# Self-attention in periods of two head pairs, with transposes in the score banks, and two norms with more banks

## The chip, the cores and the metric

One core of a Trainium2 chip runs the whole program in one launch. The metric is device time in microseconds; times before are of three runs. TensorE (PE) multiplies, VectorE (DVE) and ScalarE (ACT) work on SBUF and PSUM, GpSimd (POOL) on SBUF, SyncE (SP) issues the DMAs. The program splits PSUM into eight banks of 512 float32 columns. Everything is float32; PE takes an ordinary float32 matmul as two instructions, a transpose as one.

## The reference

A stack on 16 sequences of 256 tokens, width 128: four mamba layers, an RMS norm, then seven stages: cross-attention, self-attention, cross-attention, feed-forward, self-attention, cross-attention, feed-forward. What the change touches:

```
h = rmsnorm(h, final_norm_w)                          # behind mamba

h = layer_norm(x, g1, b1)                             # a self-attention stage, 16 heads of 64
q, k, v = h @ wq, h @ wk, h @ wv
p = softmax(q @ k.T * 64 ** -0.5)                     # 256 x 256 a head and sequence
x = (p @ v) @ wo + x

h = layer_norm(x, g3, b3)                             # a feed-forward stage
a, gate = split(h @ w_ff + b_ff)                      # 2 x 512 columns
x = (a * gelu(gate)) @ w_out + b_out + x
```

## The kernel before

`hT` holds all tokens in SBUF, features on partitions. Each stage is a block in which every engine runs its own list in order; semaphores tie the lists together. No planner is there: the order on an engine is the order in which its function issues.

Self-attention (`SelfAttention.run`) works on one sequence ("batch") after another and inside it on eight pairs of heads. `batches` writes out the first and last batch and loops over two at a time between them. For a pair, PE does `qk_mm` (q and k of 128 features into bank `W[0]`, L1013), `scores` (64 rows of the array for each head of the pair, into `S[0]`, `S[1]`, L1033), `trans` (four transposes a head into `T[0]`, `T[1]`, L1044), `pv` (64 columns of the array for each head, into `O`, L1055) and `out_mm` (L1064). A batch also has four `v_mm` (L1023) and two matmuls of the norm, `centred` and `var` (L1069, L1073), all in `W[1]`. The steps of a pair are staggered: in step p PE issues scores of pair p+1, transposes of p, output of p-2, q/k of p+3, pv of p-1. DVE takes the maximum (`maximum`, L1205), the reciprocal (L1211) and the transposed copy (`pt_ev`, L1216); ACT the exponentials with their sums (`expo`, L1148) and copies of q/k (L1133), values (L1139) and output (L1154); POOL divides (L1254). The norm of the next batch goes through ACT and DVE beside it (`square`, `rsqrt`, `scaled`, `shift`, L1128).

`FeedForward.run` first norms all eight blocks of two sequences: `centred(m)` into one of four banks, `square`, `var` (two banks), `rsqrt` (Ln and Exp), `scaled`, `shifted`. PE issues three centred matmuls, then in turn `centred(m + 3)` and `var(m)`; `centred` waits until the block four before it was scaled. Only then do `up`, GELU, `gated` and `down` run. `final_norm` does eight blocks, one at a time, in one bank, in a loop.

Of the kernel before, what the change touches and what calls it, by code (L numbers as in the profile page):

```python
# [5 lines left out]
F32 = mybir.dt.float32  # L6
F32R = mybir.dt.float32r
BF16 = mybir.dt.bfloat16
ALU = mybir.AluOpType
# [3 lines left out]
P = 128  # L13
# [933 lines left out]
class SelfAttention:  # L947
# [3 lines left out]
    def __init__(self, nc, ps, sem, hT, ident, centre, ones_mean, eps):  # L951
        self.nc, self.ps, self.hT, self.ident = nc, ps, hT, ident
        self.centre, self.ones_mean, self.eps = centre, ones_mean, eps
        self.sem = {k: sem("s_" + k) for k in (
            "wq", "xc_mm", "sqx", "var_mm", "lnv", "rstd", "hn0", "hn",
            "qk_mm", "qk_ev", "v_mm", "v_ev", "s_mm", "mx", "ex", "rec", "pn",
            "t_mm", "pt_ev", "pv_mm", "o_ev", "out_mm", "res")}

    def run(self, index, w, vecs, has_bias, next_loads):
        nc, ps, s, hT, ident = self.nc, self.ps, self.sem, self.hT, self.ident  # L960
        n0 = index * NB
        PAIRS = HEADS // 2
        NV = 2 * NT
        AHEAD = 3
        with ExitStack() as ctx:
# [3 lines left out]
            sqx = sb("sqx", [P, SEQ], F32)  # L969
            lnv = sb("lnv", [P, SEQ], F32)  # L970
# [3 lines left out]
            QK = [sb(f"QK{i}", [P, 2, SEQ], F32) for i in range(AHEAD + 1)]  # L974
            V = [sb(f"V{q}", [P, NT, INNER], F32) for q in range(2)]
            pb = [sb(f"pb{i}", [P, NT, SEQ], F32) for i in range(4)]
            pT = [sb(f"pT{i}", [P, NT, SEQ], F32) for i in range(4)]
            OT = [sb(f"OT{i}", [P, SEQ], F32) for i in range(2)]
            nmx = [sb(f"nmx{i}", [P, NT], F32) for i in range(4)]
            sm = [sb(f"sm{i}", [P, NT], F32) for i in range(4)]  # L980
            rc = [sb(f"rc{i}", [P, NT], F32) for i in range(4)]
            S, T, W, O, OUT = [ps(0), ps(1)], [ps(2), ps(3)], [ps(4), ps(5)], ps(6), ps(7)

            def slot(p, e):
                return 2 * (p % 2) + e

            def after(eng, semaphore, value):

                if not (isinstance(value, int) and value <= 0):
                    eng.wait_ge(semaphore, value)  # L990

            def each(n, p, first, last, todo):

                if p < 0 and not first:
                    todo(n - 1, p + PAIRS)
                elif 0 <= p < PAIRS:
                    todo(n, p)
                elif p >= PAIRS and not last:
                    todo(n + 1, p - PAIRS)

            with nc.Block() as block:
# [5 lines left out]
                def _(pe):  # L1007
                    def qk_mm(n, q, p):
                        after(pe, s["qk_ev"], n * PAIRS + p)
                        if p == 0:  # L1010
                            pe.wait_ge(s["hn"], n + 1)
                        for i, x in enumerate(("q", "k")):
                            mm = pe.matmul(W[0][:, i * SEQ:(i + 1) * SEQ], w[x][:, p * P:(p + 1) * P], hn[q][:],  # L1013
                                           start=True, stop=True)
                        mm.then_inc(s["qk_mm"], 1)

                    def v_mm(n, q, i):
                        t, f = i // 2, i % 2
                        if i:
                            pe.wait_ge(s["v_ev"], n * NV + i)  # L1020
                        else:
                            pe.wait_ge(s["hn"], n + 1)
                        pe.matmul(W[1][:], hn[q][:, t * P:(t + 1) * P], w["v"][:, f * 512:(f + 1) * 512],  # L1023
                                  start=True, stop=True).then_inc(s["v_mm"], 1)

                    def scores(n, p):
                        pe.wait_ge(s["qk_ev"], n * PAIRS + (p + 1))
                        after(pe, s["ex"], (n * PAIRS + p) * 4)
                        qk = QK[p % (AHEAD + 1)]
                        for t in range(NT):  # L1030
                            for e in range(2):
                                at = slice(DH * e, DH * e + DH)
                                mm = pe.matmul(S[e][:, t * SEQ:(t + 1) * SEQ], qk[at, 0, t * P:(t + 1) * P],  # L1033
                                               qk[at, 1, :], start=True, stop=True)
                                if t == NT - 1:
                                    mm.then_inc(s["s_mm"], 1)

                    def trans(n, p):
                        after(pe, s["pt_ev"], n * HEADS + 2 * p)
                        for e in range(2):  # L1040
                            pe.wait_ge(s["pn"], n * HEADS + (2 * p + e + 1))
                            for k in range(NT):
                                for t in range(NT):
                                    mm = pe.transpose(T[e][:, k * SEQ + t * P:k * SEQ + (t + 1) * P],  # L1044
                                                      pb[slot(p, e)][:, t, k * P:(k + 1) * P], ident[:])
                            mm.then_inc(s["t_mm"], 1)

                    def pv(n, q, p):
                        if p == 0:
                            pe.wait_ge(s["v_ev"], n * NV + NV)  # L1050
                        after(pe, s["o_ev"], n * PAIRS + p)
                        pe.wait_ge(s["pt_ev"], n * HEADS + (2 * p + 2))
                        for k in range(NT):
                            for e in range(2):
                                mm = pe.matmul(O[DH * e:DH * e + DH, :SEQ],  # L1055
                                               V[q][:, k, p * P + DH * e:p * P + DH * e + DH],
                                               pT[slot(p, e)][:, k, :], start=(k == 0), stop=(k == NT - 1))
                        mm.then_inc(s["pv_mm"], 1)

                    def out_mm(n, p):  # L1060
                        pe.wait_ge(s["o_ev"], n * PAIRS + (p + 1))
                        if p == 0:
                            after(pe, s["res"], n)
                        pe.matmul(OUT[:, :SEQ], w["o"][:, p, :], OT[p % 2][:], start=(p == 0),  # L1064
                                  stop=(p == PAIRS - 1)).then_inc(s["out_mm"], 1)

                    def centred(n, b):
                        after(pe, s["v_ev"], n * NV)
                        pe.matmul(W[1][:, :SEQ], self.centre[:], x_of(hT, b), start=True, stop=True).then_inc(s["xc_mm"], 1)  # L1069

                    def var(n):
                        pe.wait_ge(s["sqx"], n + 1)
                        pe.matmul(W[1][:, SEQ:], self.ones_mean[:], sqx[:], start=True, stop=True).then_inc(s["var_mm"], 1)  # L1073

                    def prologue(n, q):
                        centred(n, 0)
                        var(n)
                        pe.wait_ge(s["wq"], index + 1)
                        for p in range(AHEAD):
                            qk_mm(n, q, p)  # L1080
                            if p == 0:
                                scores(n, 0)
                        for i in range(NV):
                            v_mm(n, q, i)

                    def step(n, b, q, first, last):
                        for p in range(PAIRS):
                            each(n, p + 1, first, last, scores)
                            if p == 1 and not last:
                                centred(n + 1, b + 1)  # L1090
                            if p == 2 and not last:
                                var(n + 1)
                            trans(n, p)
                            if p >= 2 or not first:
                                each(n, p - 2, first, last, out_mm)
                            each(n, p + AHEAD, first, last, lambda m, r: qk_mm(m, q if r >= AHEAD else 1 - q, r))
                            each(n, p - 1, first, last, lambda m, r: pv(m, q if r < PAIRS - 1 else 1 - q, r))
                            if p >= 4 and not last:
                                v_mm(n + 1, 1 - q, p - 4)
                        if last:  # L1100
                            out_mm(n, PAIRS - 2)
                            pv(n, q, PAIRS - 1)
                            out_mm(n, PAIRS - 1)

                    pe.wait_ge(w["sem"], w["count"])
                    batches(pe, n0, prologue, step)

                @block.scalar
                def _(act):
                    a = nc.scalar.activation  # L1110

                    def square(n):
                        act.wait_ge(s["xc_mm"], n + 1)
# [591 lines left out]
```

## Time and profile before

| | |
|---|---|
| median of 3 runs | 4944.16 us (4940.16 to 4946.38) |
| the profiled execution | 4947.0 us; span from first to last instruction 4945.2 us, mean granted clock 0.945 |
| busy, share of the span | PE 88%, PEld (weight loads, beside PE) 55%, DVE 73%, ACT 63%, POOL 60% |

A busy PE is not a PE at its peak, since matmuls are pipelined; starts are exact, ends are modelled. The page's slices of the span, in tenths (9 is 90% or more); PEclk is the granted TensorE clock:

```
PE   6888888888888888777776989999999899999998
DVE  4999998998999999999995655555565355555563
ACT  5666666666666666677774556666654366666553
POOL 4888888888888888888883334444332044344330
PEclk8999999999999999999997999999999999999999
```

Mamba runs until 2649 us, the final norm to 2684; self-attention is the stage from 2921 to 3584 and that from 3932 to 4595; the FF stages start at 3816 and 4828.

### The profile page before, as it was taken

The page shows a single profiled execution, that of the slowest core. Times are in us where ns is not written, and L with a number is a line of the kernel's source. Part 1 is how long each engine was busy: PE and PEld are TensorE (multiplying, and loading weights), DVE is VectorE, ACT ScalarE, POOL GpSimd, SP SyncE. Part 2 cuts the span into 40 slices and gives each one's busy share as a digit, 9 for nine tenths or more (in the row PEclk, how much of TensorE's full clock was granted, in tenths as well). Part 3 has the DMA queues.
Part 4 walks back from the last instruction along what each step waited for, and adds up shares of the span by engine and source line. Part 5 has one row for each costly group of instructions (what it writes and reads, how often), then busy time and mean ns, then how long its engine had stood idle before and what let it go on. Part 6 is the DMA issues. An engine that isn't in the chain of part 4 may idle for free. (4 is left out here: it accounts for less than half of the span.)

```text
span 4945.2 us, 64084 instructions
## 1 busy us (share of the span) xinstructions
PE 4332.3 (88%) x18792; PEld 2735.3 (55%) x18792; DVE 3596.4 (73%) x4593; ACT 3099.7 (63%) x7020; POOL 2954.7 (60%) x2190
## 2 busy tenths in 40 slices
PE   6888888888888888777776989999999899999998
PEld 3545555555544554555554666666666366666663
DVE  4999998998999999999995655555565355555563
ACT  5666666666666666677774556666654366666553
POOL 4888888888888888888883334344332044344330
PEclk8999999999999999999997999999999999999999
DMA  4333334333333333333331000000000000000000
GB/s 150 132 130 129 129 129 137 129 132 129 130 137 130 132 129 129 130 138 140 136 139 37 0 15 1 0 1 0 1 7 17 15 1 0 0 0 0 7 0 17
DMA packets 88464, 360.94 MB, mean 73 GB/s; under 512 B 11424, under 2 KB 18496, under 8 KB 88224
## 3 DMA queue, kind: packets, MB, share of 16 engines
q1 hardware_dynamic: 88224, 358.23, 20.4%
q8 instruction: 90, 1.47, 0.1%
q14 instruction: 150, 1.23, 0.1%
HBM read 353.47 MB, written 4.72 MB: 72 GB/s over the span
## 5 line engine op out<-in xcount | busy, mean ns | idle before, releaser
L242 PE MATMUL banks<-st,ident 128*128 128x320 f32 (+1 forms) x4096 | 1336.2, 462 | 483.2 <-POOL st L558 265.7
L550 POOL TENSOR_TENSOR dbu<-dtx,Bb 128x640 f32<-128x640 f32 x1024 | 1554.5, 1547 | 0.1
L382 ACT ACTIVATE banks<-dt,aneg 128x320 f32<-128x320 f32 x2048 | 1000.2, 521 | 527.9 <-DVE st L474 515.7
L242 PEld LDWEIGHTS banks<-st,ident 128*128 128x128 f32 x4096 | 787.6, 203 | 975.5 <-DVE st L474 381.5
L466 DVE TENSOR_TENSOR_SCAN banks<-banks,dbu 128x641 f32<-128x641 f32 x768 | 1143.7, 1489 | 143.9 <-POOL dbu L550 81.2
L1254 POOL TENSOR_TENSOR pb_s<-pb_s,rc_s 128x512 f32<-128x512 f32 x512 | 521.4, 1039 | 789.8 <-DVE rc_s L1211 789.8
L1205 DVE TENSOR_REDUCE nmx_s<-banks 128x2 f32<-128x512 f32 x512 | 330.0, 686 | 532.5 <-PE banks L1033 532.5
L474 DVE TENSOR_TENSOR st<-banks,Cb 128x640 f32<-128x640 f32 (+1 forms) x768 | 606.7, 790 | 57.9 <-DVE banks L466 0.5
L1148 ACT ACTIVATE pb_s<-banks,nmx_s 128x256 f32<-128x256 f32 x1024 | 470.9, 472 | 249.9 <-DVE nmx_s L1205 249.9
L558 POOL TENSOR_TENSOR st<-st,Cb 128x640 f32<-128x640 f32 (+1 forms) x256 | 376.3, 1470 | 227.0 <-DVE st L466 225.5
L938 POOL TENSOR_TENSOR pb_x<-pb_x,rc_x 128x1024 f32<-128x1024 f32 x96 | 182.6, 1902 | 377.0 <-DVE rc_x L885 377.0
L466 DVE TENSOR_TENSOR_SCAN st<-banks,dbu 128x641 f32<-128x641 f32 x256 | 379.8, 1483 | 0.5 <-ACT banks L382 0.5
L1216 DVE COPY pT_s<-banks 128x512 f32<-128x512 f32 x512 | 345.7, 679 | 2.6 <-PE banks L1044 2.6
L202 PE MATMUL banks<-hn,wconv 128*128 128x320 f32 x1024 | 301.1, 437 | 3.5 <-DVE hn L444 3.5
L1033 PE MATMUL banks<-QK_s 64*128 64x256 f32 x2048 | 292.3, 404 | 4.0 <-ACT pb_s L1148 2.6
L1044 PE MATMUL banks<-ident,pb_s 128*128 128x128 f32 x2048 | 276.8, 278 | 2.1 <-POOL pb_s L1254 2.1
L1055 PE MATMUL banks<-pT_s,V_s 128*64 128x256 f32 x2048 | 277.7, 392 | 0.0
L1013 PE MATMUL banks<-hn_s,weights 128*128 128x256 f32 x1024 | 268.2, 385 | 5.8 <-ACT hn_s L1128 4.5
L1033 PEld LDWEIGHTS banks<-QK_s 64*128 64x128 f32 x2048 | 177.6, 187 | 160.1 <-issue 139.8
L1044 PEld LDWEIGHTS banks<-ident,pb_s 128*128 128x128 f32 x2048 | 224.0, 141 | 73.6 <-issue 54.9
L202 PEld LDWEIGHTS banks<-hn,wconv 128*128 128x128 f32 x1024 | 196.5, 192 | 85.7 <-DVE hn L444 5.3
L1013 PEld LDWEIGHTS banks<-hn_s,weights 128*128 128x128 f32 x1024 | 196.5, 193 | 36.1 <-issue 7.0
(146 smaller groups left out, 6402.8 us busy)
## 6 DMA issues: line engine op xcount, KB each, us to landing
Bb<-scratch SPq DMA_DIRECT2D x256, 640.0 KB, 3.8
Cb<-scratch SPq DMA_DIRECT2D x256, 640.0 KB, 3.8
scratch<-bcf SPq DMA_DIRECT2D x64, 40.0 KB, 3.4
hT<-in_xT SPq DMA_DIRECT2D x1, 2048.0 KB, 8.9
cwb<-in_cw SPq DMA_DIRECT2D x8, 256.0 KB
out_xT<-hT SPq DMA_DIRECT2D x8, 256.0 KB, 2.1
wi<-in_wi SPq DMA_DIRECT2D x4, 256.0 KB
weights<-in_L_qT SPq DMA_DIRECT2D x1, 512.0 KB, 3.8
```

The lines of the kernel that those rows point to most:

```text
L202: mm = pe.matmul(F[h][:, :TOK], wconv[layer(n) % 2][:, k, h * P:(h + 1) * P], hn[:, k:k + TOK], start=(k == 0), stop=(k == TAPS - 1))
L242: mm = pe.matmul(PY[:, h, used(n):TOK], ident[:], STH[i % RING][:, h, used(n):TOK], start=False, stop=(i == NS - 1))
L382: e = a(DAH[i % 2][:, h, :TOK], dt[n % 2][:, h, :], ACT.Exp, scale=aneg[layer(n) % 2][:, h, i:i + 1])
L466: v.tensor_tensor_scan(h, x, dbu[i % RING][:, :UNIT + TOK], 0.0, ALU.mult, ALU.add).then_inc(s["scan"], 1)
L474: v.tensor_tensor(STH[i % RING][:, :, t:TOK], DAH[i % 2][:, :, t:TOK], bcast(Cb[i // CHUNK][:, i % CHUNK, t:], 1, HALF), ALU.mult).then_in ...
L550: gp.tensor_tensor(DBUH[i % RING][:, :, :TOK], dtx[n % 2][:], bcast(Bb[i // CHUNK][:, i % CHUNK, :], 1, HALF), ALU.mult).then_inc(s["dbu"], 1)
L558: gp.tensor_tensor(h, h, bcast(Cb[i // CHUNK][:, i % CHUNK, t:], 1, HALF), ALU.mult).then_inc(s["pmul"], 1)
L1013: mm = pe.matmul(W[0][:, i * SEQ:(i + 1) * SEQ], w[x][:, p * P:(p + 1) * P], hn[q][:], start=True, stop=True)
L1033: mm = pe.matmul(S[e][:, t * SEQ:(t + 1) * SEQ], qk[at, 0, t * P:(t + 1) * P], qk[at, 1, :], start=True, stop=True)
L1044: mm = pe.transpose(T[e][:, k * SEQ + t * P:k * SEQ + (t + 1) * P], pb[slot(p, e)][:, t, k * P:(k + 1) * P], ident[:])
L1148: a(pb[i][:, t, :], S[e][:, t * SEQ:(t + 1) * SEQ], ACT.Exp, bias=nmx[i][:, t:t + 1], accum_out=sm[i][:, t:t + 1]).then_inc(s["ex"], 1)
L1254: gp.tensor_tensor(pb[i][:], pb[i][:], bcast(rc[i][:], 2, SEQ), ALU.mult).then_inc(s["pn"], 1)
```

## The change

Self-attention: the loop and the first and last batch become one list of 64 periods (four a batch) written out, with two pairs of heads in a period `g`. PE issues scores of g+1, q/k of g+2, output of g-2, transposes of g, values, the norm's matmuls, pv of g-1. There are four score banks; the transposes go into the score bank of their head, once the exponentials of the next period's scores have read it, and the separate transpose banks are gone. `W[0]` and `W[1]` both take q/k; values use `W[0]`, the norm `W[1]` after it. ACT copies the centred bank to SBUF (`xc`) behind the square, so that `var` may overwrite it. q/k, probability and transposed buffers are doubled. The FF norm gets six centred banks, three squared buffers and all six first `centred` ahead of `var(0)`; `up` and `down` wait for the blocks that free their banks. `final_norm` is written out with two banks, three squared buffers, and squares two blocks ahead. The diff, cut to its core (the DVE and POOL functions are indexed by `g` and the head `h` likewise):

```diff
-            S, T, W, O, OUT = [ps(0), ps(1)], [ps(2), ps(3)], [ps(4), ps(5)], ps(6), ps(7)
+            S, W, O, OUT = [ps(i) for i in range(4)], [ps(4), ps(5)], ps(6), ps(7)
+            def norm_batch(g, lead):
+                n, rest = divmod(g + lead, PER)
+                return n if rest == 0 and 0 < n < NB else None
...
+                    def qk_mm(g):
...
+                            if g:
+                                pe.wait_ge(s["qk_ev"], 2 * (g0 + g - 1) + i + 1)
+                                if i == 0:
+                                    pe.wait_ge(s["v_ev"], g0 + g)
+                                else:
+                                    w1_read(pe, g - 3)
+                            for k, x in enumerate(("q", "k")):
+                                mm = pe.matmul(W[i][:, k * SEQ:(k + 1) * SEQ], w[x][:, p * P:(p + 1) * P], hn[n % 2][:],
...
+                    def v_mm(g):
...
+                            pe.wait_ge(s["qk_ev"], 2 * (g0 + g + 2) + 1)
+                        pe.matmul(W[0][:], hn[n % 2][:, t * P:(t + 1) * P], w["v"][:, f * 512:(f + 1) * 512],
...
+                    def scores(g):
+                        for i in range(2):
+                            pe.wait_ge(s["qk_ev"], 2 * (g0 + g) + i + 1)
...
+                            if g >= 2:
+                                pe.wait_ge(s["pt_ev"], 4 * (g0 + g - 2) + 2 * i + 2)
...
+                    def trans(g):
+                        for h in range(4):
+                            pe.wait_ge(s["pn"], 4 * (g0 + g) + h + 1)
+                            if inside(g + 1):
+                                pe.wait_ge(s["ex"], 8 * (g0 + g + 1) + 2 * h + 2)
...
+                                    mm = pe.transpose(S[h][:, k * SEQ + t * P:k * SEQ + (t + 1) * P],
+                                                      pb[g % 2][h][:, t, k * P:(k + 1) * P], ident[:])
...
+                    for g in range(-2, NG + 2):
+                        if inside(g + 1):
+                            scores(g + 1)
+                        if inside(g + 2):
+                            qk_mm(g + 2)
+                        if inside(g - 2):
+                            out_mm(g - 2)
+                        if inside(g):
+                            trans(g)
+                        if value_chunk(g):
+                            v_mm(g)
+                        if norm_batch(g, PER + 1):
+                            centred(norm_batch(g, PER + 1), g)
+                        if norm_batch(g, PER):
+                            var(norm_batch(g, PER), g)
+                        if inside(g - 1):
+                            pv(g - 1)
...
+                    for g in range(-2, NG + 2):
+                        if value_chunk(g - 1):
+                            v_ev(g - 1)
+                        if inside(g - 2):
+                            o_ev(g - 2)
+                        if norm_batch(g, PER):
+                            square(norm_batch(g, PER))
+                        if norm_batch(g, PER - 1):
+                            rsqrt(norm_batch(g, PER - 1))
+                        if inside(g + 1):
+                            expo(g + 1)
+                        if norm_batch(g, PER - 1):
+                            shift(norm_batch(g, PER - 1))
+                        if inside(g + 2):
+                            qk_ev(g + 2)
...
+                    for g in range(-2, NG + 2):
+                        for h in range(4):
+                            if inside(g + 1):
+                                maximum(g + 1, h)
+                        if norm_batch(g, PER - 1):
+                            scaled(norm_batch(g, PER - 1))
+                        for h in range(4):
+                            if inside(g + 1):
+                                reciprocal(g + 1, h)
+                            if inside(g):
+                                pt_ev(g, h)
...
-            XC, VAR = [ps(0), ps(1), ps(4), ps(5)], [ps(2), ps(3)]
+            XC, VAR = [ps(0), ps(1), ps(4), ps(5), ps(6), ps(7)], [ps(2), ps(3)]
...
-                    for m in range(3):
+                    for m in range(NX):
                         centred(m)
                     for m in range(BLOCKS):
-                        if m + 3 < BLOCKS:
-                            centred(m + 3)
                         var(m)
+                        if m + NX < BLOCKS:
+                            centred(m + NX)
...
+            for m in range(2):
+                square(m)
+            for m in range(BLOCKS):
+                if m + 2 < BLOCKS:
+                    square(m + 2)
                 act.wait_ge(s["ms_mm"], m + 1)
```

## Rows read from the trace of the kernel before

**Rows 1.** Busy us (and count) of PE, PEld, DVE, ACT, POOL in 50 us; clock; DMA.
```profile
3300.00:3350.00 50.00, 50.00 (x313) 32.63 (x312) 28.35 (x63) 32.12 (x109) 20.37 (x20) 1.00 0.00 1
```

**Rows 2.** Timeline, PE alone: start, us to the last end, line, count merged.
```profile
3201.35 1.14 PE L1033 MATMUL banks<-QK_s 64*128 64x256 f32 x8
3202.41 1.09 PE L1044 MATMUL banks<-ident,pb_s 128*128 128x128 f32 x8
3203.35 0.60 PE L1064 MATMUL banks<-OT_s,weights 128*128 128x256 f32 x2
3203.78 1.03 PE L1013 MATMUL banks<-hn_s,weights 128*128 128x256 f32 x4
3204.74 1.08 PE L1055 MATMUL banks<-pT_s,V_s 128*64 128x256 f32 x8
3205.75 1.13 PE L1023 MATMUL banks<-weights,hn_s 128*128 128x512 f32 x2
3206.81 1.13 PE L1033 MATMUL banks<-QK_s 64*128 64x256 f32 x8
```

**Rows 3.** Timeline, DVE: the first stage's residuals of batches 0 and 14.
```profile
2989.46 0.48 DVE L1222 SCALAR_TENSOR_TENSOR hT<-banks,vecs,hT 128x256 f32 x1
...
3554.62 0.47 DVE L1222 SCALAR_TENSOR_TENSOR hT<-banks,vecs,hT 128x256 f32<-128x256 f32 x1
```

**Rows 4.** Timeline, DVE and ACT, beside rows 2.
```profile
3201.74 0.50 ACT L1128 ACTIVATE hn_s<-hns_s,vecs 128x256 f32<-128x256 f32 x1
...
3202.51 1.29 DVE L1205 TENSOR_REDUCE nmx_s<-banks 128x2 f32<-128x512 f32 x2 [1.06 <-PE banks L1033]
...
3203.24 0.47 ACT L1148 ACTIVATE pb_s<-banks,nmx_s 128x256 f32<-128x256 f32 x1 [1.00 <-DVE nmx_s L1205]
...
3204.32 0.16 DVE L1211 RECIPROCAL rc_s<-sm_s 128x2 f32<-128x2 f32 x1
3204.39 0.67 DVE L1216 COPY pT_s<-banks 128x512 f32<-128x512 f32 x1
...
3204.60 0.48 ACT L1148 ACTIVATE pb_s<-banks,nmx_s 128x256 f32<-128x256 f32 x1
...
3205.05 0.61 ACT L1133 ACTIVATE QK_s<-banks 128x512 f32<-128x512 f32 x1
```

**Rows 5.** The page's DMA queues: code transfers, MB, share of 16 engines.
```profile
q14 instruction: 150, 1.23, 0.1%
```

**Rows 6.** Timeline of the final norm: its first block and its last multiply.
```profile
2651.13 0.63 ACT L1498 ACTIVATE sq_n<-hT 128x512 f32<-128x512 f32 x1
2651.81 2.07 PE L1490 MATMUL banks<-sq_n,ones_mean 128*128 128x512 f32 x2 [2.73 <-ACT sq_n L1498]
2653.92 0.69 ACT L1500 ACTIVATE lnv_n<-banks,eps 128x512 f32<-128x512 f32 x1 [2.16 <-PE banks L1490]
...
2655.38 0.75 DVE L1512 SCALAR_TENSOR_TENSOR hT<-hT,vecs,rstd_n 128x512 f32<-128x512 f32 x1 [5.84 <-ACT rstd_n L1503]
...
2683.66 0.75 DVE L1512 SCALAR_TENSOR_TENSOR hT<-hT,vecs,rstd_n 128x512 f32 x1 [3.28 <-ACT rstd_n L1503]
```

**Rows 7.** Timeline of the first FF norm, from its first matmul to the first GELU.
```profile
3815.93 3.67 PE L1321 MATMUL banks<-hT,centre 128*128 128x512 f32 x8 [0.85 <-PEq L655]
...
3819.43 1.02 PE L1326 MATMUL banks<-sqx_f,ones_mean 128*128 128x512 f32 x2
...
3823.72 1.02 PE L1326 MATMUL banks<-sqx_f,ones_mean 128*128 128x512 f32 x2
...
3843.54 0.68 ACT L1372 ACTIVATE lnv_f<-banks,eps 128x512 f32<-128x512 f32 x1
...
3845.27 0.68 ACT L1372 ACTIVATE lnv_f<-banks,eps 128x512 f32<-128x512 f32 x1
...
3846.59 0.69 ACT L1372 ACTIVATE lnv_f<-banks,eps 128x512 f32<-128x512 f32 x1
...
3849.59 0.69 ACT L1389 ACTIVATE gl_f<-banks,vecs 128x512 f32<-128x512 f32 x1 [0.36 <-PE banks L1336]
```

More of the change, by code:

```diff
@@ L992, in each @@
[L992 to L999, printed above, removed]
+            pb = [[sb(f"pb{q}{h}", [P, NT, SEQ], F32) for h in range(4)] for q in range(2)]
+            pT = [[sb(f"pT{q}{h}", [P, NT, SEQ], F32) for h in range(4)] for q in range(2)]
+            OT = [sb(f"OT{q}", [P, 2, SEQ], F32) for q in range(2)]
@@ L1017, in v_mm @@
[L1017 to L1023, printed above, removed]
-                                  start=True, stop=True).then_inc(s["v_mm"], 1)
[L1026 to L1036, printed above, removed]
@@ L1060, in out_mm @@
[L1060 to L1069, printed above, removed]
@@ L1071, in var @@
[L1071 to L1103, printed above, removed]
@@ L1105, in _, with pv @@
-                    pe.wait_ge(w["sem"], w["count"])
-                    batches(pe, n0, prologue, step)
+                    def pv(g):
+                        n, j = divmod(g, PER)
+                        pe.wait_ge(s["v_ev"], (b0 + n) * NV + (2 if j < 2 else 4))
+                        if g:
+                            pe.wait_ge(s["o_ev"], g0 + g)
+                        for i in range(2):
+                            p = 2 * j + i
+                            pe.wait_ge(s["pt_ev"], 4 * (g0 + g) + 2 * i + 2)
+                            for k in range(NT):
+                                for e in range(2):
+                                    mm = pe.matmul(O[DH * e:DH * e + DH, i * SEQ:(i + 1) * SEQ],
+                                                   V[n % 2][:, k, p * P + DH * e:p * P + DH * e + DH],
+                                                   pT[g % 2][2 * i + e][:, k, :], start=(k == 0), stop=(k == NT - 1))
+                        mm.then_inc(s["pv_mm"], 1)
@@ new lines, in out_mm @@
+                    def out_mm(g):
+                        n, j = divmod(g, PER)
+                        pe.wait_ge(s["o_ev"], g0 + g + 1)
+                        if j == 0 and n:
+                            pe.wait_ge(s["res"], b0 + n)
+                        for i in range(2):
+                            p = 2 * j + i
+                            mm = pe.matmul(OUT[:, :SEQ], w["o"][:, p, :], OT[g % 2][:, i, :], start=(p == 0),
+                                           stop=(p == HEADS // 2 - 1))
+                        mm.then_inc(s["out_mm"], 1)
@@ new lines, in centred, with var @@
+                    def centred(n, g):
+                        if g is not None and inside(g + 2):
+                            pe.wait_ge(s["qk_ev"], 2 * (g0 + g + 2) + 2)
+                        pe.matmul(W[1][:, :SEQ], self.centre[:], x_of(hT, n), start=True, stop=True).then_inc(s["xc_mm"], 1)
+                    def var(n, g):
+                        pe.wait_ge(s["sqx"], b0 + n + 1)
+                        if g is None:
+                            pe.wait_ge(s["xc"], b0 + n + 1)
+                        elif inside(g + 2):
+                            pe.wait_ge(s["qk_ev"], 2 * (g0 + g + 2) + 2)
+                        pe.matmul(W[1][:, :SEQ], self.ones_mean[:], sqx[:], start=True, stop=True).then_inc(s["var_mm"], 1)
@@ L1224, in residual @@
                             v.tensor_tensor(x, OUT[:, :SEQ], x, ALU.add).then_inc(s["res"], 1)
-                    def prologue(n, q):
-                        scaled(n)
-                        maximum(n, 0)
-                        for e in range(2):
-                            reciprocal(n, 0, e)
-                    def step(n, b, q, first, last):
-                        for p in range(PAIRS):
-                            if p == 2 and not first:
-                                residual(n - 1, b - 1)
-                            each(n, p + 1, first, last, maximum)
-                            for e in range(2):
-                                pt_ev(n, p, e)
-                                each(n, p + 1, first, last, lambda m, r: reciprocal(m, r, e))
-                            if p == 3 and not last:
-                                scaled(n + 1)
-                        if last:
-                            residual(n, b)
@@ L1245, in _ @@
-                    dve.wait_ge(w["sem"], w["count"])
-                    batches(dve, n0, prologue, step)
+                    dve.wait_ge(w["sem"], w["count"])
+                    scaled(0)
+                    for g in range(-2, NG + 2):
[4 more added lines that the diff above has]
+                            scaled(norm_batch(g, PER - 1))
+                        for h in range(4):
+                            if inside(g + 1):
+                                reciprocal(g + 1, h)
+                            if inside(g):
+                                pt_ev(g, h)
+                        n, rest = divmod(g - 1, PER)
+                        if rest == 0 and n > 0:
+                            residual(n - 1)
@@ L1260, in step, with divide @@
-                    def step(n, b, q, first, last):
-                        for p in range(PAIRS):
-                            each(n, p + 1, first, last, divide)
+                    def divide(g, h):
+                        gp.wait_ge(s["rec"], 4 * (g0 + g) + h + 1)
+                        x = pb[g % 2][h][:]
+                        gp.tensor_tensor(x, x, bcast(rc[g % 2][h][:], 2, SEQ), ALU.mult).then_inc(s["pn"], 1)
                     gp.wait_ge(w["sem"], w["count"])
-                    batches(gp, n0, prologue, step)
+                    gp.tensor_scalar(w["q"], w["q"], DH ** -0.5, 1.0, ALU.mult, ALU.mult).then_inc(s["wq"], 1)
@@ L1268 @@
+                    for g in range(NG):
+                        for h in range(4):
+                            divide(g, h)
 class FeedForward:
@@ L1319, in centred @@
                     def centred(m):
-                        after(pe, s["hn0"], n0 + m - 3, m < 4)
-                        pe.matmul(two(XC[m % 4][:]), self.centre[:], x_block(m), start=True, stop=True).then_inc(s["xc_mm"], 1)
+                        after(pe, s["hn0"], n0 + m - NX + 1, m < NX)
+                        pe.matmul(two(XC[m % NX][:]), self.centre[:], x_block(m), start=True, stop=True).then_inc(s["xc_mm"], 1)
                     def var(m):
@@ L1499, in step @@
+            for m in range(2):
+                square(m)
+            for m in range(BLOCKS):
+                if m + 2 < BLOCKS:
+                    square(m + 2)
                 act.wait_ge(s["ms_mm"], m + 1)
-                nc.scalar.activation(lnv[:].rearrange("p a b -> p (a b)"), MS[:], ACT.Ln, bias=eps[:, 0:1]).then_inc(s["lnv"], 1)
+                nc.scalar.activation(lnv[m % 2][:], two(MS[m % 2]), ACT.Ln, bias=eps[:, 0:1]).then_inc(s["lnv"], 1)
                 act.wait_ge(s["lnv"], m + 1)
-                act.wait_ge(s["x"], m)
```

307 lines of the change are left out of this document (141 added, 166 removed).

## The prediction

> **What bounds the kernel now.** I read the page's slices first, for where PE is full: not in mamba, which the change leaves alone, but in the two self-attention stages behind it. The table of stretches comes next: in 50 us of self-attention PE is busy for all 50 at full clock, while ACT has 32, DVE 28 and POOL 20 [rows 1]. So these stages end when PE has issued its matmuls, and only PE's own spacing counts. A busy PE need not be a PE at its best pace, so I then read PE's instructions in order of time, by their starts [rows 2]. From L1064 to L1013, two instructions over 256 columns take 0.43 us: a slot of 0.2155 us. By that measure the four slots of L1013 need 0.86, but 0.96 pass before L1055 starts: 0.10 too much at the exit. L1033 takes 1.06 (0.20 too much), L1055 1.01 (0.15), L1023 with its two double slots 1.06 (0.20), the eight half slots of L1044 0.94 (0.07). L1064 to L1013, and L1044 to L1064, lose nothing although each of those groups waits on a semaphore of its own. What the losing borders share is a change of the array's shape: full (128*128), 64 rows (L1033) or 64 columns (L1055). A change costs about 0.10 at the border, and 0.10 more at the second slot behind it (0.05 where weights are 64 columns wide, 0.07 for transposes).
>
> From the residual of batch 0 to that of batch 14 a batch takes (3554.62 - 2989.46) / 14 = 40.37 us [rows 3]. The groups add up to it: a pair of heads without values 1.06 + 0.94 + 0.43 + 0.96 + 1.01 = 4.40, with values 5.46, four of each 39.4, and the two norm matmuls (four slots, 0.86) 40.3.
>
> **The change, self-attention.** Work on PE stays: per batch 32 slots each for q/k, scores and pv (heads of a pair run side by side, so eight instructions are four slots), 16 for the output, 8 double ones for values, 64 half slots for transposes, 4 for the norm; at 0.2155 that is 25.0 + 3.4 + 6.9 = 35.3 us. So 40.37 holds about 5.0 of shape changes: 8 pairs x (0.20 + 0.07 + 0.10 + 0.15) = 4.2, 4 x 0.20 for values.
>
> After, one period does two pairs: scores of four heads, q/k, output, transposes, values, norm, pv. Three shape changes a period are left: into scores 0.10 + 0.10 at its second slot, scores to q/k 0.10 + 0.10, values to pv 0.10 + 0.05, so 0.55; four periods 2.2. That gives 35.3 + 2.2 = 37.5 a batch if PE never waits.
>
> Does it wait? Place the chain in a period of (37.5 - 0.86) / 4 = 9.2, from the first score slot [rows 2, 4]. DVE's first maximum starts 1.16 later (3201.35 to 3202.51); ACT's first exponential 0.73 after that, at 1.89, and one every 0.453 (3203.24, fourth at 3204.60): eight end at 5.5. PE does scores 1.92, q/k 1.83, output 0.86, and is at the first transpose at 4.6, at the fourth head's at 5.9. That head's bank must have been read by the exponential, at 5.5 to 5.6: 0.3 to spare. The copies of four transposes on DVE (0.67 each, with a reciprocal of 0.16 between) end near 8.4; they are wanted by the next scores at 9.2 and by their second pair at 10.2. The values matmul reuses q/k's first bank, so it needs ACT's copy of it: 5.5 + 0.61 = 6.1 to 6.2, against PE's arrival at 6.3. In the one period in four where ACT adds the norm's shift (0.50) ahead of that copy, PE stands 0.35, and all behind it on PE (norm matmul, pv) with it. So 37.5 + 0.35 = 37.85, and 40.37 - 37.85 = 2.52 a batch, 16 batches, two stages: 81 us.
>
> The rest of this edit I cost at nothing. ACT's extra copy of the centred bank (0.4, as the square beside it) and its wider output copy stand ahead of 1.89, when ACT has no exponential yet; without that cover they would cost their 0.4 a batch, 13 us. Doubled buffers are memory. Opening and drain of a stage: twice as much work lies between the first q/k and the first transposes, but they also hold fewer borders; between one period more (9) and a few us less (3) a stage, taken as 0. SP issues the same weights.
>
> Written out, the stage has no taken branches. The loop's steps sum to the groups within 0.1 a batch [rows 2, 3], so at most 0.2 a turn was lost, 7 turns and two stages: under 3 us, not counted. The Trainium skill (Runtime: NRT & Kernel Launch, Instruction fetch mechanics) says that code is fetched in order ahead of use and that a taken branch outside the window stalls the engine for a fetch. By that rule seven turns would have exposed a transfer each, 0.5 us as an estimate (150 transfers took 0.1% of 16 engines' 4945 us, [rows 5]), 3.7 us a stage, and the time would come out at 4825. The trace shows no such stall, so by the row it is nothing and the sum stands.
>
> **Final norm.** Before, eight blocks follow each other on one bank, each square, matmul, Ln, Exp and multiply: 33.3 us from 2651.13 to 2684.41 [rows 6]. After, two squares run ahead and two banks alternate. The first Ln comes at 2.8 as now; then ACT paces, with 1.73 to 1.95 a block: the first is the spacing of two Lns where nothing else holds ACT (3843.54 to 3845.27), the second the 1.32 between two Lns with no square between (3845.27 to 3846.59) and a whole square of 0.63 [rows 6, 7]. From a Ln to the end of its multiply it is 2.2 (2653.92 to 2656.13). So 2.8 + 5 x 1.75 + 2 x 1.32 + 2.2 = 16.4. If the matmul paces (2.07 here, against 1.02 for the same columns in rows 7, so at the low clock), it is 2.8 + 7 x 2.07 + 2.2 = 19.5. I take 17 off, bounds 13 and 18.
>
> **FF norm, twice.** Before, the centred matmul of block m+4 waits for block m and stands ahead of the next variance matmul on PE, so the first blocks run one after another, 4.29 us apart (3819.43 to 3823.72) and more at a low clock; the first GELU starts at 3849.59, 33.7 behind the start [rows 7]. After, six centred blocks go first: 12 slots of 0.43, so the first variance is at 5.2 instead of 3.5. Two centred matmuls still wait, so variances start at 5.2, 9.5 and 13.8; from there ACT paces: third Ln at 14.9, three steps of 1.75 and two of 1.32 to the last Ln at 22.8, and GELU 3.0 behind it, as now (3846.59 to 3849.59): 25.8. That is 8 less; one or two steps at the low clock take back 1 each. I take 7, bounds 4 and 9: 14 for both.
>
> **The sum.** 81 + 17 + 14 = 112. The profiled execution took 4947.0 (span 4945.2 and 1.8 around it), so 4835 for it; the runs' median is 2.8 lower, so 4832.
>
> **The rivals.**
> A. *ACT's chain becomes the bound.* PE's spare time is only 0.15 at the values and 0.3 at the fourth head. If eight exponentials take 0.47 each (their duration, rather than their spacing) with 0.1 of hand-over, q/k's copy ends at 6.5, PE stands 0.2 to 0.3 in each of 128 periods: 26 to 38 us back, 4865. For it: the margin is thin. Against: the spacing 0.453 is measured in a busy stage.
> B. *The border's price hangs on a pair, not on the shape.* Then the second pair's scores and pv pay again (0.20 and 0.15): 0.35 x 128 = 45, time 4877. Against: groups with waits but without a change of shape lose nothing.
> C. *The shared bank closes a ring, and it is slower.* Transposes now wait for the next group's exponentials, and the next scores for the copies out of the same bank. If the maxima start late, because DVE's copies and reciprocals of the last period are in front of them, all of it shows on PE. DVE ends its period at 8.4, or 8.9 with the residual, and is wanted at 10.3; ring slack 1.4 to 1.9. Past that and PE's 0.3, each us costs 128. The change turns slower once a period is 112 / 128 = 0.9 longer than planned; at 1.0 the time is 4832 + 128 = 4960. Against: DVE is idle for 22 of 50 us.
> D. *The margins are wider than worked out*, no stand at the shift, the norms at their upper bounds: 11 + 1 + 4 more, 4816.
>
> **Chances.** Forecast 0.58 (4816 to 4850; 0.10 of it is D), A 0.20, B 0.15, C 0.05; 0.02 for the parts just cancelling. The measurement can tell 0.2%, 10 us, from no change; only C and the last case are not faster: faster 0.93, same 0.02, slower 0.05. The range 4808 to 4880 takes in the forecast's unknowns (opening and norms), A and B, and leaves out C and half of what lies beyond B.
>
> **What would show it.** In a period after, PE's starts should be 9.2 to 9.3 apart from scores to scores; borders between scores of the first and second pair 0.2155 a slot; residuals four periods apart at 37.5 to 37.9; the values matmul waiting on the q/k copy in one period of four at most. Final norm 16 to 19 us, GELU 25 to 28 behind the FF's start. Wrong: a PE that waits for ACT's exponentials or DVE's copies in every period, or a batch over 38.5.

## The result, and the profile after

The kernel after takes 4835.38 us (median of 4 runs, 4834.26 to 4838.98) against 4945.09 of the kernel before in the same session: ratio 0.9781, 95% interval 0.9764 to 0.9798. The forecast was 4832, from 4808 to 4880. The profiled execution has a span of 4833.8 us where the kernel before has 4945.2. That difference of 111.4 divides by stage, each measured from PE's first centred matmul to that of the next stage (the norm behind mamba from its first square), in us:

| stretch | before | after | gained | predicted |
|---|---|---|---|---|
| norm behind mamba | 33.6 | 16.5 | 17.1 | 17 |
| self-attention, two stages | 662.6 + 663.7 | 626.8 + 624.6 | 74.9 | 81 |
| FF, two stages | 115.8 + 117.7 | 109.1 + 109.8 | 14.5 | 14 |
| cross-attention, three stages (not edited) | 236.7 + 231.9 + 232.1 | 232.3 + 232.0 + 230.4 | 6.0 | 0 |
| mamba (not edited) | 2651.1 | 2652.2 | -1.0 | 0 |

The total is right to 3 us, partly because a shortfall of 6 in self-attention met 6 from stages that the change doesn't touch. Below, "PE stands" means that PE has nothing it may run and waits.

In self-attention the busy times of 50 us are the same picture as [rows 1] (columns as there): PE full, nobody else near it; ACT has gone from 32 to 34, since the same work now fits in less time.

```profile
3300.00:3350.00 50.00, 49.85 (x335) 36.96 (x332) 28.73 (x66) 33.86 (x115) 20.36 (x20) 1.00 0.00 1
```

PE's timeline corresponds to [rows 2]: a period begins at L1049 (scores of four heads), then q/k, output, transposes, values, pv.

```profile
3194.83 2.00 PE L1049 MATMUL banks<-QK_s 64*128 64x256 f32 x16
...
3199.45 1.91 PE L1063 MATMUL banks<-ident,pb_s 128*128 128x128 f32 x16
3201.50 1.10 PE L1035 MATMUL banks<-weights,hn_s 128*128 128x512 f32 x2
3202.53 1.95 PE L1077 MATMUL banks<-pT_s,V_s 128*64 128x256 f32 x16
3204.41 2.00 PE L1049 MATMUL banks<-QK_s 64*128 64x256 f32 x16
...
3208.17 1.03 PE L1089 MATMUL banks<-OT_s,weights 128*128 128x256 f32 x4
3209.03 1.91 PE L1063 MATMUL banks<-ident,pb_s 128*128 128x128 f32 x16
3210.78 1.02 PE L1035 MATMUL banks<-weights,hn_s 128*128 128x512 f32 x2
3211.73 1.95 PE L1077 MATMUL banks<-pT_s,V_s 128*64 128x256 f32 x16
3213.61 2.00 PE L1049 MATMUL banks<-QK_s 64*128 64x256 f32 x16
```

From 3204.41 to 3213.61 a period takes 9.20, as planned (the two others of a batch hold a norm matmul more). The one before it takes 9.58, and the starts show where: from transposes to values 2.05 instead of 1.75, from values to pv 1.03 instead of 0.95. ACT's timeline, with DVE's maxima and copies, gives the reason (it corresponds to [rows 4]):

```profile
3196.72 0.47 ACT L1174 ACTIVATE pb_s<-banks,nmx_s 128x256 f32<-128x256 f32 x1 [0.36 <-DVE nmx_s L1217]
...
3199.88 0.50 ACT L1174 ACTIVATE pb_s<-banks,nmx_s 128x256 f32<-128x256 f32 x1
...
3200.33 0.54 ACT L1151 ACTIVATE hn_s<-hns_s,vecs 128x256 f32<-128x256 f32 x1
3200.73 1.11 ACT L1158 ACTIVATE QK_s<-banks 128x512 f32<-128x512 f32 x2
...
3205.57 2.48 DVE L1217 TENSOR_REDUCE nmx_s<-banks 128x2 f32<-128x512 f32 x4 [2.43 <-PE banks L1049]
3206.30 0.47 ACT L1174 ACTIVATE pb_s<-banks,nmx_s 128x256 f32<-128x256 f32 x1 [1.18 <-DVE nmx_s L1217]
...
3209.91 1.12 ACT L1158 ACTIVATE QK_s<-banks 128x512 f32<-128x512 f32 x2
...
3211.66 0.67 DVE L1228 COPY pT_s<-banks 128x512 f32<-128x512 f32 x1
```

Measured from the scores at 3204.41, the first maximum starts at 1.16, the first exponential at 1.89, the q/k copies at 5.50, all as placed in the prediction; DVE's last copy ends at 7.9, earlier than the planned 8.4. In the period before, the norm's shift (L1151) stands between the eighth exponential and the q/k copies, so the values matmul, which writes into the first q/k bank, finds it unread and waits. The residuals, as [rows 3], of the first stage's batches 0 and 13:

```profile
2974.41 0.48 DVE L1234 SCALAR_TENSOR_TENSOR hT<-banks,vecs,hT 128x256 f32<-128x256 f32 x1
...
3468.97 0.47 DVE L1234 SCALAR_TENSOR_TENSOR hT<-banks,vecs,hT 128x256 f32<-128x256 f32 x1
```

(3468.97 - 2974.41) / 13 = 38.04 a batch, where it was 40.37 and 37.85 was predicted. The final norm, as [rows 6]:

```profile
2652.16 1.67 ACT L1506 ACTIVATE sq_n<-hT 128x512 f32<-128x512 f32 x3
...
2654.96 0.69 ACT L1515 ACTIVATE lnv_n<-banks,eps 128x512 f32<-128x512 f32 x1 [1.13 <-PE banks L1499]
2656.73 0.67 ACT L1515 ACTIVATE lnv_n<-banks,eps 128x512 f32<-128x512 f32 x1
...
2667.60 0.75 DVE L1527 SCALAR_TENSOR_TENSOR hT<-hT,vecs,rstd_n 128x512 f32<-128x512 f32 x1 [0.48 <-ACT rstd_n L1519]
```

The first Ln is 2.80 behind the first square and the second Ln 1.77 behind it: ACT paces, and the norm ends after 16.2 us. The first FF norm, as [rows 7]:

```profile
3759.83 5.39 PE L1323 MATMUL banks<-hT,centre 128*128 128x512 f32 x12 [0.84 <-PEq L655]
...
3765.06 1.02 PE L1328 MATMUL banks<-sqx_f,ones_mean 128*128 128x512 f32 x2
...
3768.37 1.83 PE L1323 MATMUL banks<-hT,centre 128*128 128x512 f32 x2 [2.29 <-DVE hn_f L1403]
...
3769.99 1.91 PE L1328 MATMUL banks<-sqx_f,ones_mean 128*128 128x512 f32 x2
...
3775.09 5.29 PE L1328 MATMUL banks<-sqx_f,ones_mean 128*128 128x512 f32 x8
...
3776.64 0.69 ACT L1376 ACTIVATE lnv_f<-banks,eps 128x512 f32<-128x512 f32 x1 [2.87 <-PE banks L1328]
...
3784.31 0.67 ACT L1376 ACTIVATE lnv_f<-banks,eps 128x512 f32<-128x512 f32 x1
...
3786.96 1.26 ACT L1394 ACTIVATE gl_f<-banks,vecs 128x512 f32<-128x512 f32 x2
```

The first variance is 5.23 behind the start (planned 5.2), the second and third 10.16 and 15.26 (planned 9.5 and 13.8), because the matmuls at 3768.37 and 3769.99 take 1.83 and 1.91 where 1.02 is the full-clock time. From the third Ln to the last it is 7.67 (planned 7.89), and the GELU is 27.13 behind the start; in the second FF stage 25.58.

### The profile page after: what moved, and what is told of

Its sections match the earlier page's. It is cut to its first block and busy times, and to the rows that moved or that the text cites. A ratio compares the mean times of both kernels' runs of the same rounds, so it can differ in the third digit from the quotient of the medians.

```text
span 4833.8 us, 60981 instructions
## 1 busy us (share of the span) xinstructions
PE 4234.3 (88%) x18792; PEld 2778.4 (57%) x18792; DVE 3557.1 (74%) x4593; ACT 3080.5 (64%) x6924; POOL 2954.8 (61%) x2190
## 5 line engine op out<-in xcount | busy, mean ns | idle before, releaser
L1217 DVE TENSOR_REDUCE nmx_s<-banks 128x2 f32<-128x512 f32 x512 | 317.8, 682 | 348.7 <-PE banks L1049 348.7
L1049 PE MATMUL banks<-QK_s 64*128 64x256 f32 x2048 | 257.1, 391 | 0.0
L1063 PE MATMUL banks<-ident,pb_s 128*128 128x128 f32 x2048 | 247.1, 273 | 3.1 <-ACT pb_s L1174 2.3
L1077 PE MATMUL banks<-pT_s,V_s 128*64 128x256 f32 x2048 | 249.3, 385 | 0.0
L1049 PEld LDWEIGHTS banks<-QK_s 64*128 64x128 f32 x2048 | 188.2, 187 | 68.3 <-issue 48.6
L1025 PEld LDWEIGHTS banks<-hn_s,weights 128*128 128x128 f32 x1024 | 186.1, 192 | 67.9 <-issue 47.2
```

The lines of the kernel that those rows point to most:

```text
L1025: mm = pe.matmul(W[i][:, k * SEQ:(k + 1) * SEQ], w[x][:, p * P:(p + 1) * P], hn[n % 2][:], start=True, stop=True)
L1049: mm = pe.matmul(S[2 * i + e][:, t * SEQ:(t + 1) * SEQ], qk[at, 0, t * P:(t + 1) * P], qk[at, 1, :], start=True, stop=True)
L1063: mm = pe.transpose(S[h][:, k * SEQ + t * P:k * SEQ + (t + 1) * P], pb[g % 2][h][:, t, k * P:(k + 1) * P], ident[:])
```

## The experiments

**What a change of shape costs.** The theory of the prediction: PE pays for each change of the array's shape, and the change wins by leaving out half of them. The rivals: the price hangs on a pair of heads, or on waits. Two kernels put the changes back, one kind at a time, with everything else of the change kept; the same matmuls run in another order.

`e1_scores_apart`, PE's order only:

```
-    if inside(g + 1): scores(g + 1)
-    if inside(g + 2): qk_mm(g + 2)
+    for i in range(2):
+        if inside(g + 1): scores(g + 1, (i,))
+        if inside(g + 2): qk_mm(g + 2, (i,))
```

> The changed kernel, with PE's order scores of the first pair, its q/k, scores of the second pair, its q/k; the same matmuls, waits and buffers. Shape theory (the loss hangs on a change of the array's shape): two more changes a period, each 0.10 at the border and 0.10 at the second slot, 0.40 us a period, 128 periods, 51 us; up to 12 of it hidden because PE comes to the values later and stands less there: 4873 to 4886, a period 9.5 to 9.6 without norm matmuls. Rival B (the loss hangs on a pair or on a group with a wait of its own): nothing is added, 4835. Rival of freer buffers (the gain came from waits that are gone): nothing is added, 4835.

Measured: 4882.08, ratio to before 0.9873 (0.9857 to 0.9889): of the 110 us of the change, 47 are gone. PE's timeline of this kernel:

```profile
3208.97 1.13 PE L1049 MATMUL banks<-QK_s 64*128 64x256 f32 x8
3210.04 1.13 PE L1025 MATMUL banks<-hn_s,weights 128*128 128x256 f32 x4
...
3213.13 1.03 PE L1089 MATMUL banks<-OT_s,weights 128*128 128x256 f32 x4
```

Scores and q/k take 4.16 (3208.97 to 3213.13) instead of 3.76 (3204.41 to 3208.17 after): 0.40 for two shape changes more, 51 us for 128 periods. No wait was added; PE comes to the values later and stands less there (1.96 from transposes to values in the next period, 3213.99 to 3215.95, where it was 2.05), which hides a few of the 51.

`e2_pv_apart`, the values and norm matmuls between pv of the two pairs:

```
     if inside(g): trans(g)
+    if inside(g - 1): pv(g - 1, (0,))
     if value_chunk(g): v_mm(g)
     ...
-    if inside(g - 1): pv(g - 1)
+    if inside(g - 1): pv(g - 1, (1,))
```

> The changed kernel, with the values and norm matmuls moved between pv of the first and of the second pair. Shape theory: two more changes a period, pv to values 0.10 and 0.10 at its second slot, values to pv 0.10 and 0.05, 0.35 us a period, 44 us; PE comes to the values 1.0 later, so its stand there (0.4 in one period of four, 12 us) goes: 4867 to 4879. Rivals B and freer buffers: no shape price, 4823 to 4835.

Measured: 4870.24, 0.9848 (0.9831 to 0.9864), 35 us given back:

```profile
3206.82 1.91 PE L1063 MATMUL banks<-ident,pb_s 128*128 128x128 f32 x16
3208.66 1.08 PE L1078 MATMUL banks<-pT_s,V_s 128*64 128x256 f32 x8
3209.68 1.12 PE L1035 MATMUL banks<-weights,hn_s 128*128 128x512 f32 x2
3210.73 1.08 PE L1078 MATMUL banks<-pT_s,V_s 128*64 128x256 f32 x8
3211.75 2.00 PE L1049 MATMUL banks<-QK_s 64*128 64x256 f32 x16
```

From the transposes to the next scores it takes 4.93 (3206.82 to 3211.75) instead of 4.58 (3209.03 to 3213.61 after): 0.35 for two shape changes more, 45 us for 128 periods. Of that 0.09 lies at the border from the transposes into the first pv (1.84 instead of 1.75), the other 0.26 behind it. In return PE no longer stands: from transposes to pv it is 1.84, and from pv to values 1.01 or 1.02, in four periods in a row (3186.87 to 3221.29). That is 32 x 0.38 = 12 us less, so 33 in all.

Together: the price hangs on the shape, and with what follows at the second slot it is 0.15 to 0.20 a change. The two kernels put back 0.40 + 0.35 = 0.75 a period; by the sums of the prediction the change had taken out (5.0 - 2.2) / 4 = 0.70, so little is left for anything else. The Trainium skill (TensorEngine Tiling (Array Packing), Key Properties) says that a change of tiling mode, and not of the tile alone, drains TensorE. The rows agree that a change of shape costs time, 0.10 at the border; that a drain is what takes it they don't show.

**Is writing out the loops worth anything?** The kernel before with its batches written out:

```
-    step(n0, 0, 0, True, False)
-    with eng.Fori(0, NB // 2 - 1) as p:
-        step(p * 2 + (n0 + 1), p * 2 + 1, 1, False, False)
-        step(p * 2 + (n0 + 2), p * 2 + 2, 0, False, False)
-    step(n0 + NB - 1, NB - 1, 1, False, True)
+    for b in range(NB):
+        step(n0 + b, b, b % 2, b == 0, b == NB - 1)
```

> The kernel before, with both self-attention loops written out and nothing else. By the rows (the loop's batches sum to their groups): 0 to 3 us less, 4942 to 4945. By the rule of exposed code transfers at taken branches: about 7 less, 4938. Rival: writing out is what pays in the change: 60 or more less, below 4885.

Measured: 4946.7, ratio 1.000 (0.9991 to 1.001), and a pair of heads takes what it took:

```profile
3204.76 1.14 PE L1030 MATMUL banks<-QK_s 64*128 64x256 f32 x8
...
3210.22 1.13 PE L1030 MATMUL banks<-QK_s 64*128 64x256 f32 x8
```

5.46, as in [rows 2], and the first stage's batches follow each other at (3552.50 - 2987.18) / 14 = 40.38 us, where the loop had 40.37. The interval of the ratio allows at most 4.5 us less. The Trainium skill (Runtime: NRT & Kernel Launch, Instruction fetch mechanics) says that a taken branch to code outside the window stalls the engine until that code is fetched. The 7 us that the prediction's estimate gave this rule for both stages are not seen in this kernel.

**The parts alone.** Three kernels carry one part each. `e4_final_norm_alone` has the norm behind mamba, `e5_ff_norm_alone` the FF norm, `e9_self_alone` the self-attention; what they keep of before, shown by their core lines:

```
e4, against before:   -    MS = ps(0)
                      +    MS = [ps(i) for i in range(2)]
e5, against before:   -    XC, VAR = [ps(0), ps(1), ps(4), ps(5)], [ps(2), ps(3)]
                      +    XC, VAR = [ps(0), ps(1), ps(4), ps(5), ps(6), ps(7)], [ps(2), ps(3)]
e9, against after:    -    XC, VAR = [ps(0), ps(1), ps(4), ps(5), ps(6), ps(7)], [ps(2), ps(3)]
                      +    XC, VAR = [ps(0), ps(1), ps(4), ps(5)], [ps(2), ps(3)]
                      -    MS = [ps(i) for i in range(2)]
                      +    MS = ps(0)
```

> The kernel before, with the changed final norm alone. Norm theory: 17 us less, 4928, if the following cross-attention is as before. Clock theory (denser norm matmuls leave PE at full clock, and the first matmuls of the cross-attention behind it no longer run at the low clock): 4 more, 4924, with that stage 232 instead of 237 us. Rival: the cross stage's gain in the changed kernel comes from elsewhere: stage stays 237.

> The kernel before, with the changed feed-forward norm alone. FF theory: both GELUs start 25 to 28 behind their stage's first matmul instead of 33.5, 14 us less: 4931. Rival: the FF stages' gain in the changed kernel is the self-attention's end or the clock: stages as before, 4945.

> The kernel before, with the changed self-attention alone. If the parts are independent: what the norms brought by themselves (20 and 18 us of medians) is missing from the 110 of the whole change, 72 to 75 less: 4870 to 4875; both stages 624 to 627 instead of 663. Rival: part of the gain needs the norms beside it (through the clock at a stage's start): a stage over 630, time over 4880.

Measured: 4925.73, 0.9959 (0.9944 to 0.9973); 4928.69, 0.9964 (0.9950 to 0.9979); 4870.94, 0.9852 (0.9834 to 0.9870). Against the kernel before of each session that is 20, 18 and 73, together 111, where the whole change gains 108 by its ratio (110 by its medians). Each of these gains has an interval of 7 to 9 us either way, so the sum alone would not show a small effect of one part on another. The stretches do: each edited one takes alone what it takes in the whole change, the final norm 16.5, self-attention 626.9 and 624.6, the FF stages 107.7 and 109.9 (109.1 and 109.8 in the whole change, the first with a lower clock, see below).

With the final norm alone the first cross stage takes 232.3, not 236.7, and I had asked whether the shorter norm brings a better clock into it. It doesn't hold: a kernel with the new norm, `e1_scores_apart`, has 236.7 there, and two with the old, `e5_ff_norm_alone` and `e9_self_alone`, have 232.3. The cross stages of 235 us and more hold a slow group some 27 us behind their start (some of 232 us hold one too, at 24). First PE's timeline in the kernel before, then in the kernel after, at the same matmuls of the first cross stage:

```profile
2711.75 3.64 PE L669 MATMUL banks<-M_x,hn_x 128*128 128x512 f32 x4 [1.79 <-POOL hn_x L921]
```

```profile
2694.25 1.98 PE L669 MATMUL banks<-M_x,hn_x 128*128 128x512 f32 x4 [1.78 <-POOL hn_x L921]
```

The same four instructions behind the same idle time take 3.64 or 1.98: 1.7 of the 4.4 us. The granted clock of the 10 us in which they start is 0.89 and 1.00, that of the first 10 us of the stage 0.64 and 0.83. What decides it is open: each kernel has one profiled execution, so it may go with the kernel or with the execution. Over all kernels here a cross stage takes 230.4 to 236.7.

**The stand at the shift.** `e6_shift_behind_copy` moves the norm's shift on ACT behind the q/k copies:

```
-    if norm_batch(g, PER - 1):
-        shift(norm_batch(g, PER - 1))
     if inside(g + 2):
         qk_ev(g + 2)
+    if norm_batch(g, PER - 1):
+        shift(norm_batch(g, PER - 1))
```

> The changed kernel, with ACT's norm shift behind the q/k copies instead of ahead of them. Theory of the stand: in one period of four PE stood 0.38 us at the values for that copy; it goes, 32 x 0.38 = 12 us less, 4823, a batch 37.65 instead of 38.04. Rival: PE then stands elsewhere (the next batch's q/k for the shifted norm): 4835.

Measured: 4824.72, 0.9753 (0.9737 to 0.9770), 11 us below the kernel after by the medians. The two intervals still touch, but the profiles say the same: the self-attention stages take 621.1 and 618.9 instead of 626.8 and 624.6. The period in which PE stood:

```profile
3195.97 2.00 PE L1049 MATMUL banks<-QK_s 64*128 64x256 f32 x16
...
3200.59 1.91 PE L1063 MATMUL banks<-ident,pb_s 128*128 128x128 f32 x16
3202.34 1.02 PE L1035 MATMUL banks<-weights,hn_s 128*128 128x512 f32 x2
...
3205.17 1.13 PE L1049 MATMUL banks<-QK_s 64*128 64x256 f32 x8
```

It takes 9.20 (1.75 from transposes to values), like its neighbour. The first stage's residuals go from 2977.84 to 3467.46 in 13 batches: 37.66 each. So the stand was 0.38 a batch, and 37.66 is what a batch takes when PE doesn't wait.

**The order of the FF norm.** `e7_ff_order` issues three centred matmuls first and then alternates, instead of six first; banks and waits of the change stay:

```
-    for m in range(NX):
+    for m in range(3):
         centred(m)
     for m in range(BLOCKS):
         var(m)
-        if m + NX < BLOCKS:
-            centred(m + NX)
+        if m + 3 < BLOCKS:
+            centred(m + 3)
```

> The changed kernel, with PE's order in the FF norm three centred blocks, then in turn a variance and the centred block three ahead, in the six banks. Theory of the serial steps (variances waiting behind two centred matmuls that wait for their banks): Lns then come at ACT's pace from 3.7 on, GELU at 18 to 19 instead of 26, 7 to 8 a stage less, 4820. Rival: the clock is low in this stretch, four slots a block at 0.86 pace PE at 3.4 a block, GELU at 25 or later: 4835 or more.

Measured: 4818.18, 0.9741 (0.9725 to 0.9758), 17 us below the kernel after:

```profile
3758.39 2.81 PE L1323 MATMUL banks<-hT,centre 128*128 128x512 f32 x6 [0.84 <-PEq L655]
...
3761.05 1.02 PE L1328 MATMUL banks<-sqx_f,ones_mean 128*128 128x512 f32 x2
...
3762.10 0.69 ACT L1376 ACTIVATE lnv_f<-banks,eps 128x512 f32<-128x512 f32 x1 [0.26 <-PE banks L1328]
...
3763.84 0.68 ACT L1376 ACTIVATE lnv_f<-banks,eps 128x512 f32<-128x512 f32 x1
...
3775.87 1.26 ACT L1394 ACTIVATE gl_f<-banks,vecs 128x512 f32<-128x512 f32 x2
```

The first variance is 2.7 behind the start, the Lns follow 1.74 apart from the first on, and the GELU comes at 17.5 in both stages instead of 27.1 and 25.6; the stages take 99.5 and 101.7 instead of 109.1 and 109.8. PE never stands behind a centred matmul that waits for its bank. This order was run with the six banks only; what it would bring with the four banks of the kernel before is not shown.

**Both.** `e8_both` has the edits of the last two.

> The changed kernel with both of these orders. If both theories hold, 12 and 15 add: 4808. If only the shift's: 4823; only the FF's: 4820.

Measured: 4814.74, 0.9732 (0.9716 to 0.9748), the lowest median of all, though its interval overlaps that of `e7_ff_order`. The two savings measured apart would give 4808, which the interval still holds. In the profiled execution both edits do what they did alone (GELU at 17.5; self-attention 621.1 and 620.9), but the third cross stage takes 235.4, with 230.4 in the kernel after, and the second self-attention 2.1 more than in `e6_shift_behind_copy`: 7 us, as much as is missing. Both go with the clock at the start of the stage: over some 30 us it is 0.85 against 1.00 in the cross stage, 0.83 against 0.89 in self-attention.

## Why the prediction was right

**What bounds the stage, and the price of a shape change.** Right, and shown by the two kernels that put changes back (47 and 35 us). PE's starts in the kernel after give the borders that were read from [rows 2]: 0.10 into scores and 0.10 at their second slot, the same from scores to q/k, 0.09 and 0.05 into pv, together about 0.55 a period.

**Does PE wait?** In three periods of four it doesn't, in the fourth at the values matmul, 0.38 where 0.35 was planned; `e6_shift_behind_copy` shows the cause by taking it away.

**The size in self-attention: 81 predicted, 74.9 measured.** A batch takes 38.04, not 37.85. Of the 0.19, 0.03 is the stand. The rest is in the sum without waits, 37.5 against 37.66: four times sixteen transposes take 1.75 a period instead of 1.72 (0.1 a batch), the slots 0.216 and not 0.2155, and 37.54 was rounded down. 0.19 x 32 batches = 6. Opening and drain, taken as unchanged, changed by some 2 us a stage and nearly cancelled: 626.8 - 16 x 38.04 = 18.2 in the first, against 16.7 before in the same way, 16.0 against 17.8 in the second.

**Final norm.** Right: 17.1 for 17, with ACT as the pace.

**FF norm.** 6.7 and 7.9 for 7 each. The named unknown, steps at the low clock, came in both stages, most in the first, as the table of stretches shows (the granted clock is the column behind POOL's). Where the clock stays at 1.00 the GELU comes at 25.09 (last section), so it took back 2.0 and 0.5, within what was allowed for:

```profile
3766.00:3772.00 6.00, 3.61 (x5) 0.97 (x4) 1.24 (x2) 1.86 (x4) 0.00 (x0) 0.72 0.10 40
```

**Written out.** Taken as nothing, and nothing is seen (ratio 1.000, a batch 40.38 and 40.37).

**The rivals.** A (ACT's chain): no; the margins at values and fourth head were thin and held, since the exponentials kept the spacing 0.45 (3196.72 to 3199.88 for seven). Its price was worked out too high as well: 1.89 + 8 x 0.47 + 0.1 + 0.61 is 6.4, not 6.5, against PE's arrival at 6.3. B (price by pair): no; the second pair follows in scores and pv without a border, and only another shape between them brings one. C (ring): no; DVE's last copy ended at 7.9, and was planned for 8.4. D (wider margins): the norms were not at their upper bounds, and PE did stand at the shift.

**What was not predicted.** Three cross stages, which nobody edited, gave 6 us together and mamba took 1. They hid the 6 missing in self-attention: that the total came within 3 us is in part luck.

## What to carry to other kernels

Where PE is full, read its starts, not its busy time: the surplus over the slot at each border, sorted by array shape, is what can be gained, and groups of one shape belong together even at the price of doubled buffers. On an engine that must read a bank before a full PE can go on, that read goes first, and work that nobody waits for goes behind it. When banks are added to run ahead, change the order of issue with them: a matmul that waits for its bank holds back all matmuls issued behind it. Here the six banks brought 14 us in the order of the change, and the better order on top of them 17.

## What the runs showed of the chip

The clock of a stage that nobody edited isn't settled by its own code: the same four matmuls behind the same 1.8 us of idle ran in 3.64 in one profiled execution and in 1.98 in another, at a granted clock of 0.89 and 1.00 in the 10 us in which they start, and the first cross stages that hold them differ by 4.4 us. A gain of a few us that is read off one profile can be this.

In the FF norm after the change the granted clock was down to 0.72 in the stretch in which PE stood for 2.3 us until DVE had read a bank (the idle time ahead of 3768.37), and the two groups behind it took 1.83 and 1.91, near twice 1.02: the lower of the two levels, 1.2 instead of 2.4 GHz. A stand of that length does not always bring the clock down. The second FF stage of `e6_shift_behind_copy`, with the same FF code, has PE standing for 2.30 and 2.23 at the same places, and the clock stays at 1.00 (PE, ACT, and the stage's first 26 us as one stretch):

```profile
4716.89 5.39 PE L1323 MATMUL banks<-hT,centre 128*128 128x512 f32 x12 [0.78 <-PEq L655]
...
4725.43 1.12 PE L1323 MATMUL banks<-hT,centre 128*128 128x512 f32 x2 [2.30 <-DVE hn_f L1403]
...
4741.98 1.26 ACT L1394 ACTIVATE gl_f<-banks,vecs 128x512 f32<-128x512 f32 x2
...
4716.00:4742.00 26.00, 18.80 (x41) 7.02 (x40) 10.26 (x17) 16.80 (x27) 0.00 (x0) 1.00 0.00 0
```

What decides it is open. This stage also parts the 17 us of `e7_ff_order` into order and clock: its GELU comes 25.09 behind the start at full clock, that of `e7_ff_order` 17.5, also at 1.00 (3758 to 3776). So the order alone is worth 7.6 a stage, some 15 of the 17 us; the rest, 2.0 in the first stage and 0.5 in the second, is what the low clock cost the kernel after.
